# How many columns of the tile table each fetch brings, in the expert stage of a decoder layer

**Profiler page.** One profiled execution on the slowest core, in us unless ns is written; L12 is line 12 of the kernel. 1 busy time (PEld: TensorE's weight loads), 2 busy tenths in 40 slices (PEclk: granted clock), 3 DMA queues, 4 the chain that ended last, 5 costly groups with the idle time before them and its releaser, 6 DMA issues.

```text
span 704.9 us, 21516 instructions
## 1 busy us (share of the span) xinstructions
PE 636.0 (90%) x6972; PEld 568.8 (81%) x7019; DVE 429.4 (61%) x1542; ACT 337.8 (48%) x897; POOL 276.8 (39%) x442
## 2 busy tenths in 40 slices
PE   6999999998689999999999996659999999999953
PEld 4999999998467777777777775559999999999942
DVE  5467777777546787778788875514444444444436
ACT  1555555555245556556656654423333333333317
POOL 8166666674100222343222343403344433444310
PEclk7999999999798999999999999869999999999977
DMA  7999992001785556566546531946666677666555
GB/s 216 194 200 203 195 199 71 0 0 31 177 203 135 130 140 146 148 154 160 151 128 148 125 95 44 277 168 217 228 227 230 222 242 237 226 223 236 177 166 207
DMA packets 136971, 117.66 MB, mean 167 GB/s; under 512 B 44396, under 2 KB 107636, under 8 KB 136932
## 3 DMA queue, kind: packets, MB, share of 16 engines
q1 hardware_dynamic: 130548, 107.83, 58.4%
q0 software_dynamic: 4320, 8.92, 4.4%
q10 hardware_dynamic: 2064, 0.40, 0.3%
HBM read 39.99 MB, written 37.50 MB: 110 GB/s over the span
## 4 chain that ended last, share of the span: by engine, by line
PE 72%; DVE 8%; DMA 7%; SPq 6%; issue 4%; ACT 3%; POOL 0%; DVEq 0%; ACTq 0%; POOLq 0%
PE bank L1031 18%; PE bank L1040 9%; PE bank L770 6%; PE bank L855 3%; PE bank L751 3%; PE bank L891 3%; PE bank L875 3%; PE bank L878 3%; PE bank L895 2%; SPq L480 2%; PE bank L796 2%; PE bank L852 2%; PE bank L807 2%; SPq L449 2%; PE bank L734 1%
## 5 line engine op out<-in xcount | busy, mean ns | idle before, releaser
L1031 PE MATMUL bank<-xeT,w_now 128*128 128x128 f32 x1136 | 140.7, 278 | 0.0
L1031 PEld LDWEIGHTS bank<-xeT,w_now 128*128 128x128 f32 x1136 | 134.9, 195 | 0.0
L1485 DVE TENSOR_REDUCE mx<-bank 128x4 f32<-128x512 f32 x128 | 86.6, 686 | 46.7 <-PE bank L855 45.6
L1648 DVE TENSOR_TENSOR hid<-sg,bank 128x512 f32<-128x512 f32 x71 | 48.8, 688 | 96.9 <-PE bank L1031 79.7
L336 POOL TENSOR_TENSOR spare_pool<-minus_half 1x1 f32<-1x1 f32 x87 | 15.9, 183 | 222.6 <-DVE y_out L1655 109.6
L1194 ACT ACTIVATE pT<-bank 128x512 f32<-128x512 f32 x128 | 72.3, 592 | 43.4 <-PE bank L878 43.3
L670 POOL DMA_INDIRECT parts<-y_out,part_i x71 | 69.8, 983 | 31.4 <-issue 30.1
L1040 PE MATMUL bank<-w_all,hid 128*128 x568 | 76.5, 278 | 1.7 <-issue 0.7
L1040 PEld LDWEIGHTS bank<-w_all,hid 128*128 128x128 f32 x568 | 69.0, 192 | 4.0 <-issue 3.5
L651 POOL DMA_INDIRECT slots<-row,slot_i x64 | 62.7, 980 | 19.5 <-issue 19.2
L1281 ACT ACTIVATE xeT<-bank 128x128 f32<-128x128 f32 x71 | 19.7, 278 | 103.4 <-PE bank L1012 103.4
(11 more groups left out here) (256 smaller groups left out, 1481.5 us busy)
## 6 DMA issues: line engine op xcount, KB each, us to landing
w_now<-w_all SPq DMA_DIRECT2D x71, 512.0 KB
stack<-scr SPq DMA_DIRECT2D x192, 96.0 KB
slots<-pad_rows SPq DMA_DIRECT2D x8, 2145.0 KB, 28.8
xs_in<-slots SPq DMA_DIRECT2D x71, 65.0 KB
y_in<-parts SPq DMA_DIRECT2D x16, 256.0 KB, 5.7
scr<-qk_part SPq DMA_DIRECT2D x16, 192.0 KB
scr<-qk_part SPq DMA_DIRECT2D x32, 96.0 KB
x_nat<-in_x_dram SPq DMA_DIRECT2D x8, 256.0 KB, 7.9
```

The lines of the kernel that those rows point to most:

```text
L1031: last = pe.matmul(b[:, c * P:(c + 1) * P], w_now[q][:, k, c * P:(c + 1) * P], xeT[q][:, :], start=True, stop=True)
L1485: nc.vector.tensor_reduce(mx[j][:, HG * g:HG * g + HG], bank[2 + g % 2][:, :].rearrange("p (h k) -> p h k", h=HG), AX_X, ALU.max).then_inc ...
L1648: nc.vector.tensor_tensor(hid[q % 2][:, :], sg[q % 2][:, :], bank[2][:, :], ALU.mult).then_inc(m_hid, 1)
```

**Starting point.**

- median of 3 runs: 708.0 us (707.92 to 711.07)
- profiled execution, its own time: 706.67 us
- span of its profile: 704.9 us
- TensorE (PE) busy: 636.0 us, 90%
- ScalarE / VectorE / GpSimd busy: 48% / 61% / 39%
- mean granted TensorE clock: 0.954
- from 530 to 560 us: PE busy, clock: 29.89 of 30.00 us, 1.00
- from 460 to 470 us: PE busy, clock: 2.57 of 10.00 us, 0.50

**Task.**

```python
x = hidden_states.reshape(-1, h)
routing_weights = jax.nn.softmax((x @ router_w.T).astype(jnp.float32), axis=-1)
top_k_weights, top_k_index = jax.lax.top_k(routing_weights, TOP_K)
w_full = jnp.sum(jax.nn.one_hot(top_k_index, E, dtype=x.dtype) * top_k_weights[..., None], axis=1)

def expert_step(acc, ew):
    gw, uw, dw, w = ew
    hid = jax.nn.silu(x @ gw.T) * (x @ uw.T)
    return (acc + w[:, None] * (hid @ dw.T), None)
```

**Patch.** TensorE's fetch of five columns in every round of four tiles becomes a fetch of two columns in every second tile. SyncE's fetch of four columns in each round is joined by one of four rows, in place of one row for each tile. SyncE's first fetches now stand ahead of its wait for the weights in `w_all` (`wn_taken`).

```diff
-            for k in range(3):
-                sp.wait_ge(wn_taken[k], NE)
-            cols = {}
-
-            def find_cols(i, q, turn):
+            cols, rows_at = {}, {}
+
+            def find_places(i, q, turn):
                 if q == 0:
-                    _, got = nc.values_load_multi_w_load_instructions(
-                        tile_col[0:1, bass.ds(i, DEPTH)], engines=[mybir.EngineType.SP], min_val=0, max_val=(NE - 1) * F,
-                        skip_runtime_bounds_check_because="the table holds min(expert, NE - 1) * F")
-                    for k in range(DEPTH):
-                        cols[k] = got[k]
+                    for table, most, to in ((tile_col, (NE - 1) * F, cols), (tile_row, PAD_ROW + (NE - 1) * P, rows_at)):
+                        _, got = nc.values_load_multi_w_load_instructions(
+                            table[0:1, bass.ds(i, DEPTH)], engines=[mybir.EngineType.SP], min_val=0, max_val=most,
+                            skip_runtime_bounds_check_because="the table holds columns and rows of tiles in these bounds")
+                        for k in range(DEPTH):
+                            to[k] = got[k]
+                    if isinstance(i, int) and i == 0:
+                        for k in range(3):
+                            sp.wait_ge(wn_taken[k], NE)
...
-                at = sp.value_load(tile_row[0:1, bass.ds(i, 1)], min_val=0, max_val=PAD_ROW + (NE - 1) * P)
-                sp.dma_start(xs_in[q][:, :], slots[bass.ds(at, P), :]).then_inc(xs_ld[q], 16)
+                sp.dma_start(xs_in[q][:, :], slots[bass.ds(rows_at[q], P), :]).then_inc(xs_ld[q], 16)
                 sp.dma_start(w_now[q][:, :, :], w_all[:, 0:2, bass.ds(cols[q], F)]).then_inc(xs_ld[q], 16)
-            tiles(sp, (find_cols, 0), (load_tile, 0))
+            tiles(sp, (find_places, 0), (load_tile, 0))
...
             def find_cols(i, q, turn):
-                if q == 0:
+                if q % 2 == 0:
                     first = i - 1 if not isinstance(i, int) or i else 0
-                    number = DEPTH + 1 if not isinstance(i, int) or i else DEPTH
+                    number = 2 if not isinstance(i, int) or i else 1
                     _, got = nc.values_load_multi_w_load_instructions(
                         tile_col[0:1, bass.ds(first, number)], engines=[mybir.EngineType.PE], min_val=0, max_val=(NE - 1) * F,
                         skip_runtime_bounds_check_because="the table holds min(expert, NE - 1) * F")
                     for k in range(number):
-                        cols[k - number + DEPTH] = got[k]
+                        cols[k - number + 2] = got[k]
...
             def down(i, q, turn):
-                last_one = isinstance(i, int) and i >= NTAB - 1
-                mine = w_all[:, 2:3, bass.ds(cols[q if last_one else (q + 1) % DEPTH - 1], F)]
+                mine = w_all[:, 2:3, bass.ds(cols[1 - q % 2], F)]
```

**Outcome.** New time over old: 0.990, so faster.

The changed kernel is faster: 703.68 us (median of 13 runs) against 711.07 us for the kernel before (13 runs, median of all), a ratio of 0.990 with a 95% interval of 0.985 to 0.995. That is about 7 us, with an interval of 4 to 10 us. In the profiled executions the span went from 704.9 to 699.4 us.

What follows compares the result with a forecast made beforehand. TensorE was taken to bound the expert stage, at about 2.79 us a tile. From 708.0 us, 3.5 us for hidden fetches and 1.5 us at the start were subtracted, giving 703.0 us, range 700.5 to 709.5.

Steps and rivals of the forecast that it cites:

- the steady part pays only what outlasts 1.31 us: Expert stage, TensorE: queued matmuls hide 1.31 us of each fetch; the rest, about 0.25 us in some 17 rounds, costs 4 us.
- three columns fewer save 0.23 us: TensorE's fetch between up and down: two columns instead of five bring 1.52 us to an estimated 1.29 us, just inside 1.31.
- The slope of 0.076 us a column: Taken from SyncE's back-to-back fetches, four columns in 516 ns and one in 289 ns, and applied to TensorE's fetch.
- 3.5 us in the steady part: Saving counted for TensorE's shorter fetches, out of the 4 us that go if fetches of two are hidden.
- the start gives 1.5 us: Start of expert stage: SyncE's earlier fetches and the second tile's missing own fetch save 1.5 us while TensorE stood idle.
- 1.2 and 0.6: Start of stage: about 1.2 us from fetching in the earlier wait, another 0.6 us at the second tile, partly eaten by transfers.
- The other side: TensorE's fetch stays near 1.5 us; 0.25 us paid 35 times, not 17: 4.5 us more, 711.0 us; slower given 0.12.

**Why the prediction came out right, and which of its steps did not hold.**

The forecast was 703.0 us from 708.0 us, 5 us faster; measured was a ratio of 0.990 (0.985 to 0.995), about 7 us. In the traces the expert stage went from 214.1 to 206.8 us. That the changed kernel's own median, 703.7 us, lies so near 703.0 is partly luck: the kernel before had 708.0 us in three runs and 711.1 us in thirteen, and the gain was larger than forecast by about as much.

**The main cause.** In TensorE's instruction queue the down product stands behind the fetch of its column, and in the traces it starts only after the fetch has ended: in the kernel before a fetch from 550.07 to 551.76 us was followed by down at 552.01 us. Of a fetch behind gate and up the matmuls already queued hide 1.31 us, and the rest holds up the array. Fetches of five columns took 1.54 us in the median and made the tiles behind them late by 4.3 us in sum; fetches of two took 0.55 us, and no tile was late. The sum of all fetch lengths less 1.31 us agrees with the lateness of the tiles behind them: 4.3 and 4.3 us before, 0 and 0 in the changed kernel, 6.5 and 6.5 us with SyncE's half of the change alone, 16.2 and 16.2 us with five columns every second tile. With TensorE's half alone it is 1.8 us, and the tiles were late by 2.2, of which 0.3 us at one tile have no long fetch. Bringing five columns in place of two every second tile, from the same first column and with nothing else different, moved the changed kernel from a ratio of 0.990 to one of 1.011.

**That the steady part pays only what outlasts 1.31 us: right.** It was read off three tiles of the profile before and held for every fetch behind gate and up.

**That three columns fewer save 0.23 us, which brings the fetch just under 1.31 us: wrong in size.** The slope of 0.076 us a column had come from two single fetches on SyncE, and the one of four was SyncE's first, 0.52 us; its next fetch of four, in the same profile, took 0.31 us. On TensorE, with little other traffic, one column took 0.31 us, two 0.55 us and five 1.25 us, so that five and two differ by 0.70 us. The two-column fetch was not just inside the 1.31 us but had 0.75 us to spare, and what the forecast counted as 3.5 us in the steady part was 4.3 us. The Trainium skill, "Runtime: NRT & Kernel Launch", in "Instruction fetch mechanics", puts the runtime's own register loads at about 200 ns for each register. TensorE's steady fetches lie somewhat above, at 0.25 to 0.31 us a column, but SyncE's four columns in 0.31 us do not agree, and the measurement decides.

**That the start gives 1.5 us: right, and it is SyncE's half.** From the last weight copy to the first gate matmul the time fell from 7.9 to 6.4 us, and with SyncE's half alone it was 6.4 us too. With the wait put back ahead of the fetches it was 7.3 us: 0.9 us come from fetching during the wait and the other 0.6 us, by difference, from not fetching a row between two tiles' transfers. The forecast had 1.2 and 0.6, less something for the transfers: the second tile's weights were asked for 2.1 us sooner and took 0.6 us longer to come.

**The other side, a fetch of fixed length paid twice as often: did not happen.** Two columns took 0.55 us where five from the same place took 1.7 to 1.9 us, and number is free below 1.31 us: one column for each of the 71 tiles left every tile at 2.79 us.

**Missed altogether.** A fetch's length also depends on what runs beside it. With TensorE's half alone every second fetch of two columns took 1.43 us from 516 to 663 us, and 1.8 us of lateness stayed. With SyncE's half alone the fetch of five grew from 1.54 to 1.70 us and the lateness to 6.5 us, and with five columns every second tile, SyncE's half being in, the fetch at that place of the round took 1.70 us too. So in the traces the two halves save more together than apart; each is one trace, and the measured ratios, 0.990, 0.996 and 0.990 for both halves, are too wide to show it. Also not foreseen were 0.8 us for one late transfer in the profile before, which another execution need not have: TensorE's half alone had no such wait in the steady part either. Another 0.5 us are the moment at which TensorE's clock rose. 4.3 + 1.5 + 0.8 + 0.5 = 7.1, of the stage's 7.3 us.

**What stays open.** What lengthens a fetch from 0.55 to 1.43 us was not isolated: long and short ones had SyncE's first issue at the same distance, 0.34 and 0.36 us, from their start. Nor is it shown that the number of columns alone sets the length. The first fetch of the stage brought four columns in 0.70 and 0.72 us in two kernels and a single one in 0.70 us in the changed kernel, and every later fetch of two or five begins one tile earlier than a round or pair does; no run moved where it begins. And the clock rose 2.9 to 3.8 us after the first gate matmul in the four kernels whose SyncE fetches ahead of the wait, and 4.2 to 5.6 us after it in the four others. Whether that is an effect of the shorter idle time ahead of the stage (4.8 us against 5.7 and 6.3) or chance was not tried.

**What to carry to other kernels.**

A register fetch in the queue of the engine that sets the time cost its length less most of the work queued when it started (1.31 of 1.79 us hidden, 0.7 of 1.0), so several short fetches behind a long group of matmuls were free where one long fetch was not; both numbers can be read from the trace before loads are batched or moved. Moving a fetch ahead in the code is no gain by itself: ahead of gate and up it started behind 1.0 us of work in place of 1.79 us, and the kernel became 2% slower. Loads that depend only on a table belong ahead of a wait for something else, which gave 0.9 us here.

**What the hardware showed that I had not expected.**

- Fetches of registers from SBUF on TensorE took 0.31, 0.55 and 1.25 us for 1, 2 and 5 elements with little other traffic. On SyncE four elements took as little as 0.31 us, hardly more than the 0.27 us of one, and in the steady loop of the changed kernel a second fetch of four, straight behind the first, took 0.9 us.
- The same fetch of two columns took 0.55 us or 1.43 us in one kernel, for a reason that was not found; five columns took 1.25 to 2.3 us.
- TensorE stood idle for 4.8 us ahead of the stage, and its first matmuls ran at a granted clock of 0.50 (1.2 GHz), where the gate and up group took 3.62 us in place of 1.95. The Trainium skill, "TensorE: Matmul & The Clock Gate", in "What's actually happening", says that the throttled clock is the default and activity releases it; this trace agrees, with 0.50 from 466 to 472 us and 0.99 from 472 to 474 us.
